# Attention on one core: the keys' low part as two rounds of 32x32 matmuls, placed around the value block at the end of each pair

## The chip, the cores and the metric

The kernel runs on one core of a Trainium2 chip. The metric is the device time of one execution in microseconds (us); the time before is the median of three runs. TensorE's matmuls are called PE in the profile and its weight loads PEld, VectorE is DVE, ScalarE is ACT, GpSimd is POOL, and SyncE, which only starts DMAs here, is SP.

## The reference

One transformer layer with adaptive layer norm, on x of 16 sequences x 512 positions x 256 channels: attention with 16 heads of 16 channels, then a feed-forward part in which a router keeps 4 of 16 blocks of hidden units. The change touches the attention alone:

```
Q, K, V = (h @ Wq + bq), (h @ Wk + bk), (h @ Wv + bv)      # 16 heads of 16 channels
E = (rel_sinusoidal_enc(T, D) @ Wpos + bpos)               # 1023 relative positions
scores_K = einsum('bhqd,bhkd->bhqk', Q, K)
scores_E = rel_to_abs(einsum('bhqd,rhd->bhqr', Q, E))
att = softmax((scores_K + scores_E) / sqrt(dh), axis=-1)
O = einsum('bhqk,bhkd->bhqd', att, V)
```

## The kernel before

Three parts run one after the other: `project` (layer norm, Q, K, V, E, to about 204 us), `attend` (204 to about 1690 us) and `ffn` (to the end).

**How attention is tiled.** A head's queries are taken in 64 steps of 8 per sequence (R = 8, S = 64). Two steps make a pair (u = 0, 1), 16 pairs make a chunk, two chunks a head: 32 pairs a head, 512 in all. The scores of one step are a tile of 128 partitions (4 strips of 32, one for each group g of four sequences) by 512 keys, one PSUM bank. `s_ps` holds two pairs (`half` = 0, 1) of two steps each, so four banks; `o_ps`, the sum over keys of attention times values, has the other four, one for each group g.

**TensorE's work for one pair**, in program order (block at L774 to L846):

1. `values(vb, buf, c)` (L807): one block of 16 f32 matmuls, each with 32 rows (the keys of one of 16 key blocks c, for group g in partitions 32g) and 32 columns, moving 256. Each f32 matmul shows in the profile as two weight loads and two matmuls, 32 and 32 for the block. It reads `pt`, the transposed attention of the chunk before, and adds to `o_ps`. The blocks lag three pairs (LAG) behind the chunk.
2. `scores(...)` (L776): for u = 0 and then 1, three rounds with `stat_e` and `e_shift` and one with `stat_k` and the high part of the keys (`k_rep[.., 0]`), at L780. A round is 4 f16 matmuls of 128 rows x 32 columns, one for each strip, moving 512.
3. The low part of the keys (`k_rep[.., 1]`), L793 to L799: 8 f16 matmuls of 64 rows x 32 columns, moving 512. Step u = 0 uses partitions 0 to 63 and u = 1 uses 64 to 127. The last one raises `s_ready`.

The 64 rows are four sequences x 16 channels. The queries are stored so that the high part of an even step lies in partitions 0 to 63 of `stat_k` and that of an odd step in 64 to 127, and `k_rep[.., 1]` holds the keys' low part in both halves.

**What the other engines do with a pair.** DVE waits for `s_ready` and takes the row maximum (L746); ACT scales it (L708) and does two exponentials (L712), each raising `exp_done`; DVE transposes the result into `pt` (L752) and raises `t_done`. TensorE's scores of pair k + 2 wait for the exponentials of pair k, whose PSUM half they overwrite. POOL builds `stat_k` and `stat_e` for two pairs at a time (L680, L684), in two slots; it waits for `s_ready` of the pairs that used the slot. After a chunk's last value block (`pv_done`) ACT copies `o_ps` out (L718, `o_ready`). SP stores outputs and loads the next head's operands after `o_ready` and `s_ready`.

Nothing but each engine's program order and these semaphores sets the order of the work. `skip_group_check` is set on all the matmuls, and their accumulation flags are written by hand.

Of the kernel before, what the change touches and what calls it, by code (L numbers as in the profile page):

```python
# [29 lines left out]
B, T, D, H = 16, 512, 256, 16  # L30
DH = D // H
# [5 lines left out]
R, S = 8, 64  # L37
G, BG = 4, 4
# [15 lines left out]
def alone(eng, passage):  # L54


    eng.sem_inc(passage, 1)
# [496 lines left out]
def attend(nc, io, scr, keep, sb, pb, sem):  # L554

    CH = 32
    NCH = S // CH
    QS = 4
    SETS = CH // QS
    PAIRS = CH // 2  # L560
    KB = 32
    NC = T // KB
    LAG = 3
    FILL_A, FILL_B = 8, 22
    q_rep, q_shift, k_rep, head_in = keep["q_rep"], keep["q_shift"], keep["k_rep"], keep["head_in"]
# [3 lines left out]
    stat_k = sb("stat_k", [P, 2, QS, G, BG, R], f16)  # L569
# [6 lines left out]
    s_ps = pb("s_ps", [P, 2, 2, T], f32)  # L576
    o_ps = pb("o_ps", [P, G, T], f32)

    v_in = [sem("v_in0"), sem("v_in1")]
    stat_ready = sem("stat_ready")  # L580
    s_ready = sem("s_ready")
    neg_ready = sem("neg_ready")
    shift_ready = sem("shift_ready")
    exp_done = sem("exp_done")
# [7 lines left out]
    passage_pe, passage_pool, passage_sp = sem("passage_pe"), sem("passage_pool"), sem("passage_sp")  # L592

    LOADS = 8
    HP = S // 2
# [3 lines left out]
    with nc.Block() as block:  # L599
# [173 lines left out]

        @block.tensor  # L774
        def _(pe):
            def scores(hp, step, n, slot, half, sets):  # L776

                def strips(u, stat, moving, start, stop):
                    for g in range(G):
                        last_ = nc.tensor.matmul(s_ps[32 * g:32 * g + 32, half, u], stat(g), moving(g),  # L780
                                                 start=start, stop=stop, skip_group_check=True)
                    return last_

                for u in (0, 1):
                    pe.wait_ge(exp_done, n + u + 1)
                    if half == 0 and u == 0:
                        pe.wait_ge(stat_ready, sets)
                    at = S - 1 - step - u
                    for i, (ql, el) in enumerate(((u, 0), (1 - u, 0), (u, 1))):
                        strips(u, lambda g: stat_e[:, slot, 2 * half + u, ql, BG * g:BG * g + BG],  # L790
                               lambda g: e_shift[hp][:, el, at:at + T], i == 0, False)
                    strips(u, lambda g: stat_k[:, slot, 2 * half + u, g], lambda g: k_rep[hp][:, 0, g], False, False)
                for g in range(G):  # L793
                    for u in (0, 1):
                        high = slice(u * BG * DH, (u + 1) * BG * DH)
                        last_ = nc.tensor.matmul(s_ps[32 * g:32 * g + 32, half, u],  # L796
                                                 stat_k[high, slot, 2 * half + u, g], k_rep[hp][high, 1, g],
                                                 start=False, stop=True, skip_group_check=True)
                last_.then_inc(s_ready, 1)  # L799

            def values_begin(n):

                pe.wait_ge(t_done, n * PAIRS + 2)
                pe.wait_ge(o_ready, n + 2)
                alone(pe, passage_pe)

            def values(vb, buf, c):  # L807

                for bl in range(BG):
                    for g in range(G):  # L810
                        rows = slice(KB * g, KB * g + KB)
                        last_ = nc.tensor.matmul(o_ps[32 * bl:32 * bl + 32, g, 0:CH * R], vq[vb][rows, bl, c],  # L812
                                                 pt[buf][rows, :, c * KB + bl * R:c * KB + bl * R + R],
                                                 start=(c == 0), stop=(c == NC - 1), skip_group_check=True)
                if c == NC - 1:
                    last_.then_inc(pv_done, 1)

            pe.wait_ge(fill_ready, FILLS)
            for hh in range(H // 2):
                for hp in (0, 1):  # L820
                    pe.wait_ge(head_in[hp], 16 * LOADS * (hh + 1))
                    pe.wait_ge(e_in[hp], 16 * R * (hh + 1))
                    alone(pe, passage_pe)
                    for cp in range(NCH):
                        for i in range(PAIRS):
                            if i < LAG:
                                values(1 - hp, cp, NC - LAG + i)
                            else:
                                if i == LAG:
                                    if cp:  # L830
                                        pe.wait_ge(v_in[hp], 16 * G * (hh + 1))
                                        alone(pe, passage_pe)
                                    values_begin(hh * (2 * NCH) + (hp * NCH + cp))
                                values(hp if cp else 1 - hp, 1 - cp, i - LAG)
                            sets = hh * (4 * NCH * SETS) + (hp * NCH * SETS + cp * SETS + i // 2 + 1) * 2
                            scores(hp, cp * CH + 2 * i, hh * (2 * S) + (hp * S + cp * CH + 2 * i), i // 2 % 2, i % 2, sets)
            for c in range(NC - LAG, NC):
                values(1, 0, c)
            values_begin(LAST)
            for c in range(NC):  # L840
                values(1, 1, c)
# [456 lines left out]
def program(nc, io, out):  # L1298
# [17 lines left out]
    with ExitStack() as whole:  # L1316
        sb = tools(whole)[0]
        keep = {
            "mods": sb("mods", [P, 6 * KD, B], f32),
            "ident": sb("ident", [P, P], f32),  # L1320
            "bv": sb("bv", [P, KD], f32),
            "wo_hi": sb("wo_hi", [P, KD, D], f16), "wo_lo": sb("wo_lo", [P, KD, D], f16),
            "wr_hi": sb("wr_hi", [P, KD, NBLK], f16), "wr_lo": sb("wr_lo", [P, KD, NBLK], f16),
            "e_shift": [sb(f"e_shift{i}", [P, 2, EW + 1], f16) for i in (0, 1)],
            "e_in": [tools(whole)[2](f"e_in{i}") for i in (0, 1)],
        }
        with ExitStack() as heads:
            sb, _, sem = tools(heads)
            keep.update({
                "q_rep": [sb(f"q_rep{i}", [P, G, T], f16) for i in (0, 1)],  # L1330
                "q_shift": [sb(f"q_shift{i}", [P, 2, B, S], f16) for i in (0, 1)],
                "k_rep": [sb(f"k_rep{i}", [P, 2, G, T], f16) for i in (0, 1)],
                "vq": [sb(f"vq{i}", [P, BG, T // 32, 2 * DH], f32) for i in (0, 1)],
                "probs": sb("probs", [P, 2, 2 * T], f32),
                "o_acc": sb("o_acc", [P, G, R, S], f32),
                "mask_b": sb("mask_b", [P, BG, R], f16),
                "mask_r": sb("mask_r", [P, R], f16),
                "head_in": [sem(f"head_in{i}") for i in (0, 1)],
                "masks_in": sem("masks_in"),
            })  # L1340
            for part in (project, attend):
                with ExitStack() as ctx:
                    part(nc, io, scr, keep, *tools(ctx))
        with ExitStack() as ctx:
            ffn(nc, io, scr, keep, *tools(ctx), out)
# [45 lines left out]
```

## Time and profile before

| | |
|---|---|
| median of 3 runs | 2193.43 us (2193.17 to 2195.12) |
| the profiled execution | 2193.11 us |
| its span, first to last instruction | 2191.3 us, so 1.8 us lie around it |
| granted TensorE clock, mean over the span | 0.982 of full speed |
| attention | 512 pairs, one every 2.85 us |
| PE busy | 2093.7 us (96%) |

The page gives for each engine its busy time; a group of instructions has a line, an engine, output and inputs, shapes, count, busy time and mean time of one. Matmuls are pipelined and their ends are modelled, so for the array the times at which matmuls start say more than their busy time.

### The profile page before, as it was taken

The numbers are of one execution on the slowest core, as the hardware profiler recorded it, in microseconds if no ns is written. First come the engines' busy times: TensorE is split into PE (matmuls) and PEld (weight loads), VectorE is DVE, ScalarE is ACT, GpSimd is POOL, SyncE is SP. The second block draws the span as 40 slices with busy tenths as digits, with TensorE's granted clock in tenths as the row PEclk, the third lists the DMA queues.
The fourth block names the chain that finished last, engine by engine and source line by source line (L and its number), as shares of the span: only waits on it lengthen the run. The fifth ranks groups of instructions, "written<-read, shape, count | busy, mean of one in ns | idle before, by whom it ended". The sixth has DMA issues, their size and how long they took to land. (4 is left out here: it accounts for less than half of the span.)

```text
span 2191.3 us, 95992 instructions
## 1 busy us (share of the span) xinstructions
PE 2093.7 (96%) x41952; PEld 1003.6 (46%) x41968; DVE 1712.2 (78%) x2219; ACT 1109.0 (51%) x2095; POOL 1028.2 (47%) x1339
## 2 busy tenths in 40 slices
PE   7995999999999999999999999999997499999998
PEld 4562333333333333333333333333333266666665
DVE  5774888888888888888888888888885577777775
ACT  3563555555555555555555555555553244444444
POOL 2332666666666666666666666666662000000000
PEclk9997999999999999999999999999999699999999
DMA  5778121232322323123221232212100422222320
GB/s 156 233 238 175 23 51 24 47 48 39 53 24 48 47 38 54 24 48 47 39 53 24 48 48 41 51 24 48 24 14 15 144 68 82 82 82 78 84 86 32
DMA packets 313227, 141.48 MB, mean 65 GB/s; under 512 B 213764, under 2 KB 298372, under 8 KB 312756
## 3 DMA queue, kind: packets, MB, share of 16 engines
q1 hardware_dynamic: 294676, 118.47, 26.3%
q10 hardware_dynamic: 18208, 17.68, 2.7%
q8 instruction: 308, 5.05, 1.0%
q14 instruction: 35, 0.29, 0.0%
HBM read 91.44 MB, written 44.66 MB: 62 GB/s over the span
## 5 line engine op out<-in xcount | busy, mean ns | idle before, releaser
L780 PE MATMUL s_ps<-e_shift,stat_e 128*32 128x512 f16 x12288 | 848.8, 382 | 3.0 <-POOL stat_e L684 3.0
L746 DVE TENSOR_REDUCE neg_max<-s_ps 128x2 f32<-128x1024 f32 x512 | 627.1, 1225 | 246.7 <-PE s_ps L796 246.2
L680 POOL TENSOR_TENSOR stat_k<-q_rep,mask_b 128x128 f16<-128x128 f16 x1024 | 479.0, 499 | 512.4 <-PE s_ps L796 506.6
L712 ACT ACTIVATE probs<-s_ps,shift 128x512 f32<-128x512 f32 x1024 | 647.5, 683 | 48.6 <-ACT shift L708 1.5
L752 DVE STREAM_TRANSPOSE pt<-probs 128x1024 f32<-128x1024 f32 x513 | 633.2, 1234 | 0.0
L684 POOL TENSOR_TENSOR stat_e<-q_shift,mask_r 128x1024 f16<-128x1024 f16 x256 | 484.8, 1894 | 0.0
L780 PEld LDWEIGHTS s_ps<-e_shift,stat_e 128*32 128x32 f16 x12288 | 281.4, 96 | 438.5 <-issue 201.0
L812 PE MATMUL o_ps<-pt,vq 32*32 32x256 f32 x16992 | 393.9, 388 | 26.1 <-DVE pt L741 22.4
L708 ACT ACTIVATE shift<-neg_max 128x2 f32<-128x2 f32 x512 | 104.2, 204 | 617.0 <-DVE neg_max L746 617.0
L780 PE MATMUL s_ps<-k_rep,stat_k 128*32 128x512 f16 x4096 | 398.4, 379 | 0.0
L1049 POOL TENSOR_TENSOR rstd<-vare,half 128x4 f32<-128x4 f32 x16 | 16.1, 1006 | 427.9 <-DVE vare L1091 427.9
L796 PE MATMUL s_ps<-k_rep,stat_k 64*32 64x512 f16 x4096 | 210.0, 387 | 0.0
L812 PEld LDWEIGHTS o_ps<-pt,vq 32*32 32x32 f32 x16992 | 141.6, 103 | 148.2 <-issue 146.4
L780 PEld LDWEIGHTS s_ps<-k_rep,stat_k 128*32 128x32 f16 x4096 | 108.8, 96 | 113.0 <-issue 0.5
L796 PEld LDWEIGHTS s_ps<-k_rep,stat_k 64*32 64x32 f16 x4096 | 57.2, 89 | 218.0 <-issue 218.0
L1259 PE MATMUL f_ps<-w_lo,r_hi 128*128 128x256 f16 x512 | 139.5, 273 | 0.0
L1259 PE MATMUL f_ps<-w_hi,r_lo 128*128 128x256 f16 x512 | 139.5, 273 | 0.0
L1259 PE MATMUL f_ps<-w_hi,r_hi 128*128 128x256 f16 x512 | 139.5, 272 | 0.0
L1012 ACT ACTIVATE r_full<-r_ps,b 128x512 f32<-128x512 f32 x128 | 87.9, 687 | 46.9 <-PE r_ps L1247 29.6
L1145 DVE TENSOR_TENSOR r_lo<-r_full,r_hi 128x512 f16<-128x512 f32 x128 | 81.8, 687 | 27.3 <-ACT r_hi L1014 27.3
L1243 PE MATMUL r_ps<-h_hi,w_hi 128*128 128x512 f16 x256 | 97.6, 381 | 0.8
L1243 PE MATMUL r_ps<-h_lo,w_hi 128*128 128x512 f16 x256 | 97.0, 379 | 0.0
(156 smaller groups left out, 1853.2 us busy)
## 6 DMA issues: line engine op xcount, KB each, us to landing
k_rep<-qk_scratch SPq DMA_DIRECT2D x62, 256.0 KB, 5.2
qk_scratch<-qk SPq DMA_DIRECT2D x96, 128.0 KB
x_in<-in_x SPq DMA_DIRECT2D x19, 512.0 KB, 6.0
o_scratch<-o_acc SPq DMA_DIRECT2D x68, 128.0 KB, 3.6
v_scratch<-v_sb SPq DMA_DIRECT2D x16, 512.0 KB
vq<-v_scratch SPq DMA_DIRECT2D x64, 128.0 KB, 4.4
inv<-inv_scratch SPq DMA_DIRECT2D x32, 256.0 KB
pv<-o_scratch SPq DMA_DIRECT2D x32, 256.0 KB
```

The lines of the kernel that those rows point to most:

```text
L680: last_ = nc.gpsimd.tensor_tensor(stat_k[:, slot, u], q, m, ALU.mult)
L684: nc.gpsimd.tensor_tensor(stat_e[:, slot].rearrange("p u l b r -> p u (l b) r"), q.to_broadcast([P, QS, 2 * B, R]), m.to_broadcast([P, QS, ...
L708: nc.scalar.mul(shift[:, pp], neg_max[:, pp], SOFT).then_inc(shift_ready, 1)
L712: nc.scalar.activation(probs[:, pp, u * T:(u + 1) * T], s_ps[:, pp, u], ACT.Exp, bias=shift[:, pp, u:u + 1], scale=SOFT).then_inc(exp_done, 1)
L746: nc.vector.tensor_reduce(neg_max[:, pp], s_ps[:, pp], AX.X, ALU.max, negate=True)\
L752: nc.vector.transpose(pt[buf][:, at:at + 2, :].rearrange("p u j -> p (u j)"), probs[:, pp])\
L780: last_ = nc.tensor.matmul(s_ps[32 * g:32 * g + 32, half, u], stat(g), moving(g), start=start, stop=stop, skip_group_check=True)
L796: last_ = nc.tensor.matmul(s_ps[32 * g:32 * g + 32, half, u], stat_k[high, slot, 2 * half + u, g], k_rep[hp][high, 1, g], start=False, sto ...
L812: last_ = nc.tensor.matmul(o_ps[32 * bl:32 * bl + 32, g, 0:CH * R], vq[vb][rows, bl, c], pt[buf][rows, :, c * KB + bl * R:c * KB + bl * R ...
L1012: nc.scalar.activation(r_full[:, m % NR], r_ps[:, m % 2], ACT.Relu, bias=b1[:, m:m + 1], scale=1.0 / WS).then_inc(s["relu_ready"], 1)
L1243: nc.tensor.matmul(r_ps[:, m % 2], w[:, k, cols], h[:, k], start=(n == 0), stop=False)
L1259: last_ = nc.tensor.matmul(f_ps[:, t], r[:, k, t * P:(t + 1) * P], w[:, k], start=False, stop=(n == 3 * FT - 1))
```

## The change

`scores` takes the value block as a function `block`. The 8 low matmuls of 64 rows become two rounds of 8 matmuls with 32 rows. The first round uses partitions 0 to 31 for u = 0 and 64 to 95 for u = 1, the second 32 to 63 and 96 to 127. Between the two rounds stands the value block of the next pair, so the value block no longer comes ahead of the scores but inside their end. Both rounds add to the same banks and strips of `s_ps` from different rows of the array; therefore the second waits for a new semaphore `low_begun`, which the last matmul of the first round raises. `s_ready` is now raised by the second round, behind the value block. In `values` the loops are exchanged and the groups come in the order 1, 3, 0, 2. The first value block of all stands ahead of the loop and the last ones behind it; the number of value blocks stays the same.

```diff
-            def scores(hp, step, n, slot, half, sets):
+            def scores(hp, step, n, slot, half, sets, block):
...
-                for g in range(G):
-                    for u in (0, 1):
-                        high = slice(u * BG * DH, (u + 1) * BG * DH)
-                        last_ = nc.tensor.matmul(s_ps[32 * g:32 * g + 32, half, u],
-                                                 stat_k[high, slot, 2 * half + u, g], k_rep[hp][high, 1, g],
-                                                 start=False, stop=True, skip_group_check=True)
-                last_.then_inc(s_ready, 1)
+                def low_round(second, stop):
+                    for g in range(G):
+                        for u in (0, 1):
+                            rows = slice((2 * u + second) * KB, (2 * u + second + 1) * KB)
+                            last_ = nc.tensor.matmul(s_ps[32 * g:32 * g + 32, half, u],
+                                                     stat_k[rows, slot, 2 * half + u, g], k_rep[hp][rows, 1, g],
+                                                     start=False, stop=stop, skip_group_check=True)
+                    return last_
+
+                low_round(0, False).then_inc(low_begun, 1)
+                block()
+                pe.wait_ge(low_begun, n // 2 + 1)
+                low_round(1, True).then_inc(s_ready, 1)
...
             def values(vb, buf, c):
 
-                for bl in range(BG):
-                    for g in range(G):
-                        rows = slice(KB * g, KB * g + KB)
+                for g in (1, 3, 0, 2):
+                    rows = slice(KB * g, KB * g + KB)
+                    for bl in range(BG):
                         last_ = nc.tensor.matmul(o_ps[32 * bl:32 * bl + 32, g, 0:CH * R], vq[vb][rows, bl, c],
...
+            def block(pair):
+                i, n = pair % PAIRS, pair // PAIRS
+                cp, hp, hh = n % NCH, n // NCH % 2, n // (2 * NCH)
+                if i < LAG:
+                    values(1 - hp, cp, NC - LAG + i)
+                    return
+                if i == LAG:
+                    if cp:
+                        pe.wait_ge(v_in[hp], 16 * G * (hh + 1))
+                        alone(pe, passage_pe)
+                    values_begin(n)
+                values(hp if cp else 1 - hp, 1 - cp, i - LAG)
+
             pe.wait_ge(fill_ready, FILLS)
+            block(0)
...
-                            if i < LAG:
-                                values(1 - hp, cp, NC - LAG + i)
-                            else:
-                                if i == LAG:
-                                    if cp:
-                                        pe.wait_ge(v_in[hp], 16 * G * (hh + 1))
-                                        alone(pe, passage_pe)
-                                    values_begin(hh * (2 * NCH) + (hp * NCH + cp))
-                                values(hp if cp else 1 - hp, 1 - cp, i - LAG)
                             sets = hh * (4 * NCH * SETS) + (hp * NCH * SETS + cp * SETS + i // 2 + 1) * 2
-                            scores(hp, cp * CH + 2 * i, hh * (2 * S) + (hp * S + cp * CH + 2 * i), i // 2 % 2, i % 2, sets)
-            for c in range(NC - LAG, NC):
-                values(1, 0, c)
+                            pair = hh * (2 * HP) + (hp * HP + cp * PAIRS + i)
+                            scores(hp, cp * CH + 2 * i, 2 * pair, i // 2 % 2, i % 2, sets, lambda: block(pair + 1))
+            for i in range(1, LAG):
+                block(H * HP + i)
```

## Rows read from the trace of the kernel before

**Rows 1.** The page: span, PE, and three groups (busy, mean ns of one | idle before).
```profile
span 2191.3 us, 95992 instructions
PE 2093.7 (96%) x41952; PEld 1003.6 (46%) x41968; DVE 1712.2 (78%) x2219; ACT 1109.0 (51%) x2095; POOL 1028.2 (47%) x1339
...
L684 POOL TENSOR_TENSOR stat_e<-q_shift,mask_r 128x1024 f16<-128x1024 f16 x256 | 484.8, 1894 | 0.0
...
L812 PE MATMUL o_ps<-pt,vq 32*32 32x256 f32 x16992 | 393.9, 388 | 26.1 <-DVE pt L741 22.4
...
L796 PE MATMUL s_ps<-k_rep,stat_k 64*32 64x512 f16 x4096 | 210.0, 387 | 0.0
```

**Rows 2.** Waits, 300 to 1700 us: who for whom, total us, times, longest.
```profile
PEld s_ps L796 <- issue: 204.4, 481, 0.4
PEld s_ps L780 <- issue: 184.6, 449, 0.4
...
PE o_ps L812 <- DVE pt L752: 2.3, 1, 2.3
```

**Rows 3.** Timeline of one pair, all engines: start, us, what, count [idle before].
```profile
1003.31 0.11 PEld L796 LDWEIGHTS s_ps<-k_rep,stat_k 64*32 64x32 f16 x8 [0.42 <-issue]
1003.32 0.41 PE L796 MATMUL s_ps<-k_rep,stat_k 64*32 64x512 f16 x8
...
1003.65 0.74 PE L812 MATMUL o_ps<-pt,vq 32*32 32x256 f32 x32
1003.80 1.23 DVE L746 TENSOR_REDUCE neg_max<-s_ps 128x2 f32<-128x1024 f32 x1 [0.47 <-PE s_ps L796]
1003.94 1.86 POOL L680 TENSOR_TENSOR stat_k<-q_rep,mask_b 128x128 f16<-128x128 f16 x4 [1.98 <-PE s_ps L796]
1004.32 0.34 PEld L780 LDWEIGHTS s_ps<-e_shift,stat_e 128*32 128x32 f16 x12 [0.41 <-issue]
...
1004.94 1.24 DVE L752 STREAM_TRANSPOSE pt<-probs 128x1024 f32<-128x1024 f32 x1
...
1005.06 0.20 ACT L708 ACTIVATE shift<-neg_max 128x2 f32<-128x2 f32 x1 [1.29 <-DVE neg_max L746]
...
1005.35 1.26 ACT L712 ACTIVATE probs<-s_ps,shift 128x512 f32<-128x512 f32 x2
...
1006.16 0.11 PEld L796 LDWEIGHTS s_ps<-k_rep,stat_k 64*32 64x32 f16 x8 [0.42 <-issue]
```

**Rows 4.** Timeline of PE at 1003.900 us: what is under way, merged, with its count.
```profile
1003.65 0.61 PE L812 MATMUL o_ps<-pt,vq 32*32 32x256 f32 x17
```

**Rows 5.** Value blocks back to back: PE at 1671.43, 1671.44, 1671.47 and 1671.59.
```profile
1671.35 0.48 PE L812 MATMUL o_ps<-pt,vq 32*32 32x256 f32 x13
1671.35 0.49 PE L812 MATMUL o_ps<-pt,vq 32*32 32x256 f32 x14
1671.35 0.52 PE L812 MATMUL o_ps<-pt,vq 32*32 32x256 f32 x16
1671.35 0.61 PE L812 MATMUL o_ps<-pt,vq 32*32 32x256 f32 x17
```

**Rows 6.** The same blocks, weight loads under way at 1671.59, 1671.81 and 1671.99.
```profile
1671.49 0.20 PEld L812 LDWEIGHTS o_ps<-pt,vq 32*32 32x32 f32 x2
...
1671.80 0.10 PEld L812 LDWEIGHTS o_ps<-pt,vq 32*32 32x32 f32 x1
...
1671.99 0.10 PEld L812 LDWEIGHTS o_ps<-pt,vq 32*32 32x32 f32 x1
```

**Rows 7.** Busy time by stretch: PE (count), PEld (count), clock, DMA share, GB/s.
```profile
1671.35:1671.43 0.08, 0.08 (x13) 0.08 (x22) 1.00 0.00 0
...
1671.98:1672.25 0.27, 0.27 (x31) 0.26 (x30) 1.00 0.23 61
```

**Rows 8.** Timeline of the end of attention, at TensorE's last wait for DVE.
```profile
1671.35 2.13 PE L812 MATMUL o_ps<-pt,vq 32*32 32x256 f32 x96
...
1674.34 1.25 DVE L752 STREAM_TRANSPOSE pt<-probs 128x1024 f32<-128x1024 f32 x1
...
1675.70 7.18 PEld L812 LDWEIGHTS o_ps<-pt,vq 32*32 32x32 f32 x305 [2.71 <-issue]
```

**Rows 9.** Timeline of ACT at the turn of a chunk.
```profile
993.16 1.01 ACT L718 COPY o_acc<-o_ps 128x1024 f32<-128x1024 f32 x1 [0.79 <-PE o_ps L812]
994.07 0.21 ACT L708 ACTIVATE shift<-neg_max 128x2 f32<-128x2 f32 x1
```

More of the change, by code:

```diff
@@ L581, in attend @@
     s_ready = sem("s_ready")
+    low_begun = sem("low_begun")
     neg_ready = sem("neg_ready")
```

## The prediction

> **What bounds the kernel now.** I read the page first: PE is busy for 2093.7 of 2191.3 us [rows 1]. Busy time alone does not make it the bound, since ends of matmuls are modelled, so I read who waits for whom during attention [rows 2]. TensorE waits once for DVE, 2.3 us in 1400, and its weight loads otherwise wait for "issue", for no other engine. Then I read the timeline of one pair [rows 3]. Take the first low weight load (1003.31) as time 0 of a pair. The low matmuls start there; the value block starts at 0.34; the next pair's scores start at 1.01 (1004.32); its low part comes at 2.85 (1006.16). So 1.01 us go to low part and value block and 1.84 us to the scores. DVE works 1.23 + 1.24 = 2.47 of 2.85 us and idles 0.47 each time waiting for TensorE [rows 3]. TensorE's stream is the bound, and only the 1.01 us are touched.
>
> **Where the 1.01 us go.** A low matmul takes 0.39, so the last of the eight starts at 0.03 and ends at 0.42 (1003.32 + 0.41 = 1003.73) [rows 1, 3]; from that last start to the next kind of tile are 0.34 - 0.03 = 0.31. A value matmul runs as two passes on its 32x32 tile. The 17th pass to start, the first of the second passes, is under way at 1003.90 and ends at 1004.26; passes last 0.37 [rows 3, 4], so it starts at about 1003.89, 0.24 after the tile's first pass. The last pass starts at 1003.65 + 0.74 - 0.37 = 1004.02, time 0.71, and 1.01 - 0.71 = 0.30 later the scores start. Second passes wait while other tiles' first passes start past them: 16 first passes are out before any second [rows 5].
>
> The Trainium skill, "TensorE: Matmul & The Clock Gate", Part 3, says that matmuls start and end strictly in program order. These rows show another order. By the page's rule 16 tiles of two passes, each second 0.24 behind its first, would take 3.8 us instead of 0.7; I go by the rows.
>
> **A limit that the back-to-back blocks show.** At 1671.35 three value blocks follow each other. The first 13 tiles start within 0.08, 0.006 apart [rows 5, 7]; the 14th starts by 1671.44 and the 16th by 1671.47, slower. A weight load of the 17th tile goes at 1671.59 and its next one at 1671.80, and then none until 1671.99 [rows 6], though the array was free: the second load at 1671.80 follows the start of the 17th tile's first pass, on the same place as the first tile, and the 18th's place is free 0.007 later. The first block's first second pass, the 17th row, started near 1671.59 and ended at 1671.35 + 0.61 = 1671.96 [rows 5]; 0.03 later the loads go on, now two for each tile in 30 loads per 0.26, so 0.017 a tile or 0.0043 an instruction [rows 7]. A block is 64 instructions (32 + 32). I read this as a window of about 64 instructions that is given back in program order, when the oldest has ended, and refilled at 0.0043 an instruction. It explains the slow 14th to 16th tile too: the 16 low instructions ahead of them hold their places until they end, 0.39 after their starts. The skill's same page, header table, gives TensorE a queue depth of 64 with a partial reorder window; the trace agrees with the number.
>
> **The change, part by part**, in the same time.
>
> 1. *Low round one*: 8 matmuls of 32 rows in place of 8 of 64, same moving length. The trace has no f16 matmul of 32 rows. Nearest rows: 0.387 with 64 rows, 0.388 with 32 rows in f32 [rows 1]. I take no difference: starts 0 to 0.03, ends 0.39 to 0.42.
> 2. *The removed change of tile shape*: from last start to next kind 0.31, against 0.24 to the next pass on the same tile, so at least 0.07 of waiting goes; value groups 1 and 3 lie on rows that round one does not use, so all 0.31 of the distance goes: they start at 0.03. The change into the 32x32 shape from the scores replaces the change into 64x32 and the one out of it stays (0.30).
> 3. *Groups 1 and 3* (8 tiles, 0.0065 apart): first passes 0.03 to 0.08, second 0.27 to 0.32, ends 0.64 to 0.69.
> 4. *Group 0* waits for round one's tiles: first passes at about 0.23 to 0.25, second 0.45 to 0.47.
> 5. *Group 2* is the 13th to 16th tile. The window holds 16 low instructions and 12 tiles; it gives room when round one ends, at 0.39 + 0.03 = 0.42, as before. So the last first pass is at about 0.47, its second at 0.71, and by the value block the next scores start at 0.71 + 0.30 = 1.01, as now.
> 6. *Round two*: 16 instructions behind the values. When the values are in (0.48), the oldest unended one is the first second pass of group 1, ending at 0.64. The three instructions of its tile ahead of it have ended, so three of the sixteen fit; 13 come from 0.64 + 0.03 = 0.67 on at 0.0043 each, to 0.67 + 0.06 = 0.73 (0.72 unrounded). The next scores start 0.31 after the last: 1.04.
> 7. *The wait for `low_begun`*: round one ends at 0.42. No row shows TensorE waiting for itself. Nearest: DVE starts 0.07 after TensorE's end (1003.73 to 1003.80) [rows 3], TensorE 0.11 after DVE's (1675.59 to 1675.70) [rows 8]. That gives 0.49 to 0.53, hidden by the 0.67 of step 6. Uncovered it would cost at most 0.11. Queued behind it are round two and the next pair's scores.
> 8. *`s_ready`* moves from 0.42 to 0.73 + 0.39 = 1.12. From TensorE's end to the end of the first exponential are 1005.35 + 0.63 - 1003.73 = 2.25 (half of the two's 1.26) [rows 3], so it is ready at 3.37; the scores of pair k + 2, which wait for it, start at 1.04 + 2.88 = 3.92. 0.5 us of cover is left of 1.2 (1.01 + 2.85 - 2.67). POOL starts 0.21 after `s_ready` and takes 1.86 + 1.89 = 3.75 [rows 1, 3]: 1.12 + 0.21 + 3.75 = 5.08, needed at 1.04 + 2 x 2.88 = 6.80. At the turn of a chunk ACT's copy (1.01) [rows 9] starts about 0.16 after the values' end, 0.71 + 0.37 + 0.16 = 1.24, and ends at 2.25, before the row maximum is ready at 1.12 + 0.07 + 1.23 = 2.42: hidden. SP's stores and loads shift by 0.7 in a head of 92 us.
>
> Sum: 1.04 - 1.01 = +0.03 a pair, x 512 = +15. At the end the last `s_ready` is 0.70 later, and DVE's last transposes, for which TensorE waits there [rows 8], with it: +0.7. Span 2191.3 + 15.7 = 2207.0; with 1.8 around it 2208.8. The profiled run was 2193.1 against a median of 2193.4, so I say 2209. Starts read to 0.01 make +0.02 to +0.04 a pair: 2204 to 2215 is this case's own range.
>
> **Rivals.**
>
> - *The overlap pays* (faster). If the window gave each place back as its own matmul ends, or were much larger, the array would bind values and round two: group 2 at 0.25, its second pass 0.47, round two held by `low_begun` until 0.53, last start 0.55, scores at 0.86: -0.15 x 512 = -77, 2117. A part of it (such as 0.05 a pair, -26, 2168) lies between. For it: the drain removed in step 2. "TensorEngine Tiling (Array Packing)" of the Trainium skill, Key Properties, says that changing the tiling mode drains the engine and that tiles run independently; the 0.31 and 0.30 agree. Against it: the 0.18 without a load before 1671.99, with array tiles free. It decides when round two's last start is below 0.70.
> - *Even* (same). If round two's instructions find room at 0.48 (a window some 13 larger than I count), step 5 binds: 1.01, only the +0.7 stays, 2194.
> - *Blocked behind group 0* (slower). If tiles cannot pass group 0's waiting passes, the loads stop as in rows 6 for 0.19 from 0.23: resume 0.42, seven tiles 0.017 apart, last first pass 0.53, second 0.77, scores 1.07: +0.06, +31, 2224. Rows 5 show passing, but from a block in which no first pass waited.
> - *The wait drains* (much slower). If round two starts only after the values are through, it starts at 1.01 and the scores 0.34 later, at 1.35: +0.34 x 512 = +174, 2367. No row speaks for it: the waits for `exp_done`, met in time, leave no gap.
>
> **How the numbers follow.** A measurement of this kernel tells 0.2%, 4.4 us, from no change. Forecast 0.45; blocked 0.13; the wait drains 0.04; even 0.15; overlap, full or in part, 0.23. Slower is 0.45 + 0.13 + 0.04 = 0.62, same 0.15, faster 0.23. The range takes forecast, blocked (2224, with the read-off of 0.01 on top 2229) and even, and from the overlap the small part down to -0.025 a pair (2180); what is left out is some 0.15 below and 0.05 above.
>
> **What the profile would show.** Right: no gap between round one and the first value load; group 1 and 3 first, then a pause; the last thirteen instructions of round two between 0.67 and 0.73; scores every 2.88. PE's low line twice as many, 8192. Wrong: round two starting at 0.5 (even or overlap), or no start between 0.25 and 0.42 of the third group (blocked), or DVE idle time gone, which would say that the chain of step 8 became the bound.

## The result, and the profile after

The changed kernel takes 2215.57 us (median of 4 runs, 2212.82 to 2216.78) against 2194.27 us for the one before (4 runs). The ratio is 1.0088, 95% interval 1.0073 to 1.0104: slower. The two medians lie 21.3 us apart, a ratio of 1.0097, inside that interval. The forecast was 2209, range 2180 to 2230; the narrower 2204 to 2215 that the prediction calls this case's own range is missed by 0.6 us. The profiled execution took 2212.82 us, with a span of 2211.0 and a mean granted clock of 0.981, which answers to 0.982 before. One of the twelve runs of experiment 1 below took 3006.55 us at a mean granted clock of 0.653, where all other runs show about 0.98, and it is left out of the figures.

The page after, first its totals and then the groups that answer to [rows 1]:

```profile
span 2211.0 us, 104183 instructions
PE 2107.2 (95%) x46048; PEld 1151.9 (52%) x46064; DVE 1712.3 (77%) x2219; ACT 1112.7 (50%) x2095; POOL 1029.8 (47%) x1339
...
L819 PE MATMUL o_ps<-pt,vq 32*32 32x256 f32 x16992 | 552.9, 384 | 27.5 <-DVE pt L742 21.8
L798 PE MATMUL s_ps<-k_rep,stat_k 32*32 32x512 f16 x8192 | 514.7, 383 | 0.3 <-issue 0.3
```

The low part is 8192 matmuls instead of 4096, each as long as before (383 ns against 387). Busy times of the two groups rose by 159 and 305 us although the span rose by 20: the groups now run at the same time, and a group's busy time counts every stretch in which one of its matmuls is under way.

The timeline of one pair after, PE and PEld with the row maximum, answers to [rows 3]. Time 0 of this pair is 1004.50. A second pass is the second of the two matmuls in which an f32 matmul shows.

```profile
1004.50 0.11 PEld L798 LDWEIGHTS s_ps<-k_rep,stat_k 32*32 32x32 f16 x8 [0.42 <-issue]
1004.50 0.41 PE L798 MATMUL s_ps<-k_rep,stat_k 32*32 32x512 f16 x8
1004.53 0.56 PEld L819 LDWEIGHTS o_ps<-pt,vq 32*32 32x32 f32 x32
1004.53 0.83 PE L819 MATMUL o_ps<-pt,vq 32*32 32x256 f32 x28
...
1005.00 0.30 PEld L798 LDWEIGHTS s_ps<-k_rep,stat_k 32*32 32x32 f16 x8
1005.00 0.38 PE L798 MATMUL s_ps<-k_rep,stat_k 32*32 32x512 f16 x1
1005.13 0.41 PE L819 MATMUL o_ps<-pt,vq 32*32 32x256 f32 x2
1005.17 0.39 PE L798 MATMUL s_ps<-k_rep,stat_k 32*32 32x512 f16 x2
...
1005.20 0.37 PE L819 MATMUL o_ps<-pt,vq 32*32 32x256 f32 x1
1005.20 0.40 PE L798 MATMUL s_ps<-k_rep,stat_k 32*32 32x512 f16 x3
1005.53 0.34 PEld L781 LDWEIGHTS s_ps<-e_shift,stat_e 128*32 128x32 f16 x12 [0.23 <-issue]
...
1005.68 1.23 DVE L747 TENSOR_REDUCE neg_max<-s_ps 128x2 f32<-128x1024 f32 x1 [0.47 <-PE s_ps L798]
```

What is to be seen: the value block starts at 0.03, with no gap behind round one. One matmul of round two starts at 0.50, then none until 0.67, where the other seven follow; the last starts at 1005.20 + 0.40 - 0.38 = 1005.22, 0.72. The next scores start at 1.03. Before, they started at 1.01. The row maximum still idles 0.47, so DVE is not the bound.

The order inside the value block shows in what is under way on PE at 1004.755, 1004.900 and 1004.920, and the loads of round two in what is under way on PEld from 1005.0 to 1005.1:

```profile
1004.53 0.59 PE L819 MATMUL o_ps<-pt,vq 32*32 32x256 f32 x12
...
1004.53 0.66 PE L819 MATMUL o_ps<-pt,vq 32*32 32x256 f32 x20
...
1004.53 0.76 PE L819 MATMUL o_ps<-pt,vq 32*32 32x256 f32 x21
...
1005.00 0.10 PEld L798 LDWEIGHTS s_ps<-k_rep,stat_k 32*32 32x32 f16 x2
```

At 0.25 the first passes of groups 1, 3 and 0 are out (12), at 0.40 the second passes of groups 1 and 3 as well (20), and the first pass of group 2 follows only between 0.40 and 0.42 (21). Group 2 lies on the other half of the rows that round one used, and group 0 was out on its half by 0.25. So it was not the array that held group 2. Round one's 16 instructions and the 48 of groups 1, 3 and 0 are 64, and group 2 goes on when round one's oldest matmul has ended, 0.38 after its start. Round two gives the same count: when its first instructions start at 0.50, the oldest matmul that has not ended is the first tile's second pass. That one, the 60 instructions of the other 15 tiles and the 3 of round two that start (two loads and a matmul) are 64.

### The profile page after: what moved, and what is told of

The parts are those of the page before. It is cut to its first block and busy times, and to the rows that moved or that the text cites. A ratio compares the mean times of both kernels' runs of the same rounds, so it can differ in the third digit from the quotient of the medians.

```text
span 2211.0 us, 104183 instructions
## 1 busy us (share of the span) xinstructions
PE 2107.2 (95%) x46048; PEld 1151.9 (52%) x46064; DVE 1712.3 (77%) x2219; ACT 1112.7 (50%) x2095; POOL 1029.8 (47%) x1339
## 3 DMA queue, kind: packets, MB, share of 16 engines
q8 instruction: 340, 5.57, 1.0%
## 5 line engine op out<-in xcount | busy, mean ns | idle before, releaser
L819 PE MATMUL o_ps<-pt,vq 32*32 32x256 f32 x16992 | 552.9, 384 | 27.5 <-DVE pt L742 21.8
L798 PE MATMUL s_ps<-k_rep,stat_k 32*32 32x512 f16 x8192 | 514.7, 383 | 0.3 <-issue 0.3
L798 PEld LDWEIGHTS s_ps<-k_rep,stat_k 32*32 32x32 f16 x8192 | 171.7, 87 | 257.4 <-issue 218.7
L819 PEld LDWEIGHTS o_ps<-pt,vq 32*32 32x32 f32 x16992 | 262.3, 103 | 70.4 <-DVE pt L742 22.0
```

## Experiments

The kernel before, run beside them, had a median of 2193.48 for the first four kernels below (2191.18 to 2204.61) and of 2192.83 for the other four (2190.74 to 2204.18). Experiments 3 to 6 are one run each, so differences of some us in their whole times say little; they are read from their traces. A "period" is the median over attention's 511 distances between the first matmuls of neighbouring pairs: 2.849 before, 2.873 in the change.

**1. Value block first, low part in its old form.**

```diff
-                low_round(0, False).then_inc(low_begun, 1)
                 block()
-                pe.wait_ge(low_begun, n // 2 + 1)
-                low_round(1, True).then_inc(s_ready, 1)
+                for g in range(G):
+                    for u in (0, 1):
+                        high = slice(u * BG * DH, (u + 1) * BG * DH)
+                        last_ = nc.tensor.matmul(s_ps[32 * g:32 * g + 32, half, u],
+                                                 stat_k[high, slot, 2 * half + u, g], k_rep[hp][high, 1, g],
...
```

> The kernel before with one move: each pair's value block stands between the scores' last round and the low part, which keeps its 64-row form and needs no new wait. As many changes of tile shape a pair as before. Theory (a window of about 64 instructions, given back in program order when the oldest has ended): ahead of the block there are now 4 matmuls that end soon instead of the 16 low instructions that hold their places for 0.39 us, so all 16 tiles start 0.007 apart, last first pass 0.11 after the first instead of 0.13; 2.83 us a pair, -9 us, about 2185. Rival (no window; the shape changes alone set the time): 2.85 a pair, no change, 2194. Both: the row maximum waits longer within a pair and nothing waits for it.

Measured: 2198.49, ratio 1.0019 (1.0004 to 1.0034); period 2.848. The expected gain did not come. The timeline of a pair, PE, shows where it went:

```profile
1004.21 0.71 PE L813 MATMUL o_ps<-pt,vq 32*32 32x256 f32 x32
1004.86 0.43 PE L797 MATMUL s_ps<-k_rep,stat_k 64*32 64x512 f16 x8
1005.22 0.83 PE L780 MATMUL s_ps<-e_shift,stat_e 128*32 128x512 f16 x12
```

(The diff is against the changed kernel; `values` has its old order.) The value block did get 0.02 shorter, from its start to the next kind 0.65 instead of 0.67 [rows 3], and the low part 0.02 longer, 0.36 instead of 0.34: its eight matmuls stretch over 0.43 instead of 0.41. The expectation had left out that the low instructions now stand behind 64 value instructions and wait for places themselves. The late start changed hands. This fits the window theory after the fact; by itself it does not prove it, since the rival said no change as well. The ratio's 0.2% is not in the period. Of the 4.0 us between the spans of the two profiled runs (2195.3 and 2191.3), 2.0 are in single late pairs (experiments 7 and 8), 1.1 in a later start of the scores, 1.4 behind the last pair, and the period gives 0.5 back.

**2. The order of the value tiles alone.**

```diff
-                for bl in range(BG):
-                    for g in range(G):
-                        rows = slice(KB * g, KB * g + KB)
+                for g in (1, 3, 0, 2):
+                    rows = slice(KB * g, KB * g + KB)
+                    for bl in range(BG):
```

> The kernel before with only the order of the value tiles changed to that of the change (groups 1, 3, 0, 2 outside, column strips inside). Theory (window): the number of instructions and all 16 tiles' being free are as before, so 2.85 a pair, no change, 2194 within 4. Rival (the order itself costs, as four tiles on one row group start in a row): up to the 0.02 a pair that the change costs, +12, 2206.

Measured: 2193.41, ratio 0.9999 (0.9988 to 1.0010), period 2.847. No cost of the order is seen.

**3. Both rounds ahead of the value block.**

```diff
                 low_round(0, False).then_inc(low_begun, 1)
-                block()
                 pe.wait_ge(low_begun, n // 2 + 1)
                 low_round(1, True).then_inc(s_ready, 1)
+                block()
```

> The changed kernel with the value block behind both low rounds: round one, wait, round two, values. Time 0 is round one's first weight load. Both theories: round one ends at 0.42, round two starts 0.07 to 0.11 later, at 0.49 to 0.53. Theory (window): 32 low instructions leave room for 8 value tiles, 4 more come when round one ends, and the last 4 only when round two has ended, at 0.95 to 1.00; second passes to 1.24, next scores at about 1.54, so 3.38 us a pair, about 2475 in all. Rival (no window): all tiles are through their first pass by 0.77, second 0.98, next scores at 1.28, 3.12 a pair, about 2343.

Measured: 2451.65, period 3.347. The timeline of TensorE in one pair, time 0 at 1005.34; the first line is what was under way at 1005.60, when only round one had started:

```profile
1005.34 0.41 PE L798 MATMUL s_ps<-k_rep,stat_k 32*32 32x512 f16 x8
...
1005.34 0.91 PE L798 MATMUL s_ps<-k_rep,stat_k 32*32 32x512 f16 x16
1005.84 0.11 PEld L798 LDWEIGHTS s_ps<-k_rep,stat_k 32*32 32x32 f16 x8 [0.39 <-PE s_ps L798]
...
1005.93 0.98 PE L819 MATMUL o_ps<-pt,vq 32*32 32x256 f32 x32
...
1006.84 0.34 PEld L781 LDWEIGHTS s_ps<-e_shift,stat_e 128*32 128x32 f16 x12 [0.41 <-issue]
```

The wait that was disputed shows bare here: round one ends at 0.41 (its end is modelled) and round two's first load starts at 0.50. TensorE's wait for its own matmul costs 0.09 us beyond that end. The next scores start at 1.50, near the 1.54 of the window and far from the 1.28 without one. The whole is 23 us below the expected 2475, most of it by the period, 3.35 instead of 3.38.

**4. The first eight value tiles shortened.** Groups 1 and 3 move 128 instead of 256; half of their output is left out, and `o_ps` is preset to 1.

```diff
+                        k = CH // 2 if g in (1, 3) else CH
-                        ... o_ps[32 * bl:32 * bl + 32, g, 0:CH * R] ... pt[buf][rows, :, ...]
+                        ... o_ps[32 * bl:32 * bl + 32, g, 0:k * R] ... pt[buf][rows, 0:k, ...]
```

> The changed kernel with the value matmuls of groups 1 and 3 moving 128 instead of 256 (the other half of their output is left out). The first eight tiles end at about 0.43 instead of 0.64; nothing else changes. Theory (window given back in order): round two has its places by 0.49 and is all out by 0.57 instead of 0.72; the next scores are then set by group 2's second passes, 0.71 + 0.30 = 1.01 instead of 1.03: 2.85 a pair, 2203. Rival (round two cannot pass group 2's waiting second passes, which start at 0.63 to 0.70): group 2 is as before, so round two comes at 0.67 to 0.72 as before and the time stays at 2213.

Measured: 2200.01, period 2.847, as expected (2.85). PE in one pair, time 0 at 1005.13:

```profile
1005.16 0.83 PE L820 MATMUL o_ps<-pt,vq 32*32 32x128 f32 x28
1005.64 0.44 PE L798 MATMUL s_ps<-k_rep,stat_k 32*32 32x512 f16 x8
1005.76 0.45 PE L820 MATMUL o_ps<-pt,vq 32*32 32x256 f32 x4
1006.14 0.83 PE L781 MATMUL s_ps<-e_shift,stat_e 128*32 128x512 f16 x12
```

All eight of round two start from 0.51 on, ahead of group 2's four second passes, and the scores follow at 1.01. Group 2 was left as it was, so it had not been what held round two. What was shortened are the oldest tiles, and round two uses the same rows of the array as they do. Whether it waited for those tiles themselves or for places is told by the next experiment, which leaves them as they are.

**5. and 6. Fewer instructions in front of round two.** Of group 2's four tiles, two are left out in the one kernel and all four in the other (with their part of the output; `o_ps` is preset to 1 as in experiment 4).

```diff
-                    for bl in range(BG):
+                    for bl in range(BG if g != 2 else 2):
```

> The changed kernel with two of group 2's four value tiles left out (that part of the output is missing), 8 instructions fewer in a block. Theory (window of 64, given back in order): of round two's 16 instructions 3 + 8 = 11 fit at about 0.50 and 5 come from 0.67 to 0.69, last one 0.03 earlier than in the change; next scores at 1.00, 2.84 a pair, 2.03 us x 8 less, about 2197. Rival (a fixed delay of round two behind the first second passes, whatever the number): 3 early and 13 late as before, 2.87 a pair, 2213.

Measured: 2191.03, period 2.840. Round two in one pair, time 0 at 1003.45; the first line is what was under way on PEld up to 1004.10:

```profile
1003.95 0.10 PEld L798 LDWEIGHTS s_ps<-k_rep,stat_k 32*32 32x32 f16 x6
...
1003.95 0.40 PE L798 MATMUL s_ps<-k_rep,stat_k 32*32 32x512 f16 x5
1004.08 0.41 PE L819 MATMUL o_ps<-pt,vq 32*32 32x256 f32 x2
1004.12 0.40 PE L798 MATMUL s_ps<-k_rep,stat_k 32*32 32x512 f16 x3
1004.45 0.83 PE L781 MATMUL s_ps<-e_shift,stat_e 128*32 128x512 f16 x12
```

Five matmuls start at 0.50 and three at 0.67. Groups 1 and 3 are as in the change, so their tiles were free for round two at 0.50 there too. Eleven instructions are five pairs of load and matmul and one more load; in the change, three are one pair and one load, and one matmul was early. Eight instructions fewer in front let eight more through. The scores start at 1.00 as computed. The whole, one run, is 6 us below the expected 2197: the period accounts for 17 us of the distance to the change's profiled run, the shorter blocks behind the loop and fewer late pairs for the rest.

> The changed kernel with group 2's four value tiles left out, 16 instructions fewer in a block. Theory (window): all of round two fits at once and starts 0.08 after round one's end, at 0.50 to 0.53; next scores 0.31 after its last start, at 0.84 to 0.87: 2.69 to 2.71 a pair, 2120 to 2130. Rival (fixed delay): round two at 0.67 to 0.72, 2.87 a pair, 2213.

Measured: 2110.33, period 2.682. Time 0 at 1004.82:

```profile
1004.82 0.41 PE L798 MATMUL s_ps<-k_rep,stat_k 32*32 32x512 f16 x8
1004.85 0.81 PE L819 MATMUL o_ps<-pt,vq 32*32 32x256 f32 x24
1005.32 0.41 PE L798 MATMUL s_ps<-k_rep,stat_k 32*32 32x512 f16 x8
1005.66 0.34 PEld L781 LDWEIGHTS s_ps<-e_shift,stat_e 128*32 128x32 f16 x12 [0.23 <-ACT probs L713]
```

All of round two starts from 0.50 on, held only by the wait, and the scores at 0.84. This is the full overlap of what is left, with 16 instructions fewer than the whole work has. How much of the 0.19 a pair is the overlap and how much the quarter of the value work that is gone, no run here separates. The last line names the exponentials as what released the score loads, because they came last there. Its idle time of 0.23 is that of the change, where nothing was waited for, and the scores start 0.31 after round two's last start as before, so the exponentials cost nothing yet.

**7. and 8. Without the loads of later heads**, in the kernel before and in the change. From the third head on the scores use the first two heads' operands.

```diff
-                    load_head(sp, scr, keep, h + 2, hp)
-                    load_positions(sp, scr, e_shift[hp], h + 2, e_in[hp])
+                    sp.sem_inc(head_in[hp], 16 * LOADS)
+                    sp.sem_inc(e_in[hp], 16 * R)
```

> The kernel before without the loads of later heads' queries, keys and positions: from the third head on the scores are computed from the first two heads' operands; the semaphores are raised by hand. Theory (fetch): the few pairs of attention that are 0.2 to 1.5 us late are those in which TensorE's instructions arrive late behind these loads, so what the pairs take over the common period, 4.8 us before of which 1.9 in the first pair, falls to about 2.5: 2191. Rival (stalls of their own, without the loads): unchanged, 2193.5.

> The changed kernel without the same loads. Theory (fetch): its 16 more instructions a pair make the late pairs more and longer (9.8 us over the common period of 2.873 against 4.8 before), and without the loads this falls to about 2.5 as well: 2206 to 2208 against 2191 for the one before without loads, a distance of 13 to 16 (511 x 0.024 = 12 and the end) instead of 22. Rival (stalls come from the number of instructions or from the order, not from the loads): the distance stays about 20.

Measured: 2191.60, ratio 0.9986 (0.9971 to 1.0001), and 2206.48, ratio 1.0058 (1.0039 to 1.0077). The distance is 14.9 us, within the 13 to 16 expected. For the kernel before, the interval of the ratio takes in 1, so its whole time alone does not tell the theory from its rival; the traces do. First and last start of the score matmuls, one line each for the kernel before, the change, and the two without loads (min/median/max ns, then first and last start):

```profile
L780 PE MATMUL s_ps<-e_shift,stat_e x12288: 377/380/634, 208.5 to 1670.5; 128*32 128x512 f16 x199
```

```profile
L781 PE MATMUL s_ps<-e_shift,stat_e x12288: 376/380/634, 210.0 to 1689.3; 128*32 128x512 f16 x199
```

```profile
L780 PE MATMUL s_ps<-e_shift,stat_e x12288: 377/380/634, 208.8 to 1668.1; 128*32 128x512 f16 x199
```

```profile
L781 PE MATMUL s_ps<-e_shift,stat_e x12288: 377/380/631, 209.3 to 1681.4; 128*32 128x512 f16 x199
```

Attention's pairs take 1462.0 before and 1479.3 in the change, 17.3 more; without the loads 1459.3 and 1472.1, 12.8 more. The periods, 2.849 and 2.873, are the same with and without loads. So 4.5 of the 17.3 go with the loads. They lie in single late pairs. The 511 distances added up, less 511 periods, are 4.8 us before and 9.8 in the change; without the loads they are 2.2 and 2.6, nearly all of it in the first pair. Behind the first pair, six pairs before and nine in the change are over 0.1 us late, all of them among the third to sixth of a head's 32, when the loads run. Without the loads it is none and one.

Why they are late shows in the change at 1145 us, on PEld and PE, while SP's loads of keys and positions run:

```profile
1145.99 1.34 SPq L77 DMA_DIRECT2D e_shift<-e_scratch  x2
1146.92 0.15 PEld L819 LDWEIGHTS o_ps<-pt,vq 32*32 32x32 f32 x9 [1.24 <-issue]
1146.92 0.43 PE L819 MATMUL o_ps<-pt,vq 32*32 32x256 f32 x6 [0.76 <-issue]
```

In the middle of a value block, where nothing is waited for, TensorE's weight loads sit idle for 1.24 us and its matmuls for 0.76. The DMA engines are busy (their row for 40 slices of 1145.5 to 1147, in tenths, reads `9997999998999999999989989989799999938995`). The program has 8191 more instruction rows, and its instruction queue moved 340 packets and 5.57 MB instead of 308 and 5.05. That TensorE's instructions came late from memory behind the loads is my reading of this; the runs show only that the stalls go when the loads go. Nor is it shown that 16 more instructions a pair make more of them. With no more instructions a pair than the kernel before, the same sum is 6.8 us in experiment 1, 3.3 in experiment 2 and 7.7 in experiment 6; with as many as the change, it is 5.4 in experiment 3. The sums of 6.8 and more, experiment 4's 8.7 among them, all belong to kernels with low matmuls behind the value block, and no run tests that by itself. Each sum is from one profiled run.

## Why the prediction was right

Step by step, against the timeline after:

- *Bound*: TensorE's stream, as said. That its loads wait for "no other engine" left out a row of the view of [rows 2], `PEld s_ps L780 <- ACT probs L712: 13.2, 32, 0.4`. These 32 waits are 0.41 each, as long as the idle time before the scores elsewhere (0.41 in [rows 3]), so they cost nothing more.
- *Steps 1 to 3*: as said. Round one starts at 0 to 0.03 and lasts as before; the value block starts at 0.03.
- *Steps 4 and 5*: group 0 starts by 0.25 and group 2 waits until 0.41 (said: 0.23 to 0.25, and room at 0.42), and the last second pass starts at 1005.20, time 0.70 (said: 0.71).
- *Step 6*: said were three instructions at 0.48, thirteen from 0.67 to 0.72, scores at 1.04. Seen: one load and matmul and one more load at 0.50, the others from 0.67, last start 0.72, scores at 1.03. I had rounded 0.72 + 0.31 up. Experiments 4, 5 and 6 confirm the mechanism by moving its two causes separately, when the oldest ends and how many instructions stand in front. Experiment 1 missed its expected gain, and fits only after the fact.
- *Step 7*: bounds 0.07 to 0.11, measured 0.09 (experiment 3); in the change it ends at 0.50, under the 0.67 of step 6. Covered, as said.
- *Step 8*: `s_ready` is raised at 1005.20 + 0.40 = 1005.60, time 1.10 (said: 1.12). Nobody was starved; DVE's idle time before the row maximum stays 0.47.

*The sum* had +0.03 x 512 = 15 and +0.7. Measured, in the profiled runs: 511 x 0.024 = 12.3 for the period, 5 for late pairs (the pairs take 9.8 us over the common period instead of 4.8), 1.5 because attention starts later (210.0 against 208.5), 0.9 at the end: 19.7. The period was put 3 us too high. The late pairs are the term that the prediction did not have; what makes more of them in the change stays open (experiments 7 and 8). The later start is no effect of the change as far as the runs show: the same first start is at 208.8, 209.3, 209.4 and 209.6 in experiments 7, 8, 2 and 1. So the forecast is near partly by luck: a term too large and terms left out partly cancel. Its difference of +15.6 compares with 19.7 in the profiled runs and 21.3 between the medians, and the forecast of 2209 is 6.6 us low.

*The rivals*: "even" fails on the gap from 0.50 to 0.67. "Blocked behind group 0" fails on the block's last load, which starts at 1004.53 + 0.56 - 0.10 = 1004.99, time 0.49 (with a last first pass at 0.53 it would be at 0.55 or later), and on the scores, which do not come at 1.07. "The wait drains" fails on 0.09. "The overlap pays" is false of this kernel, because of the window; experiment 6 shows that the array and the wait leave room for it with 12 of the 16 tiles (scores at 0.84, where the rival had 0.86 with all of them). The Trainium skill says in "TensorEngine Tiling (Array Packing)", Key Properties, that changing the mode drains the engine. The trace agrees: some 0.3 from last start to the next kind, in each of the two changes that are left. The drain that was saved was real, and the scores still start 0.02 later.

The rule that matmuls start strictly in order ("TensorE: Matmul & The Clock Gate" of the Trainium skill, Part 3) is again not what the rows show: in experiment 4 round two's eight matmuls start at 1005.64 while four second passes of value matmuls ahead of them in the program start at 1005.76. The header table of the same page of the Trainium skill gives a queue depth of 64. The trace agrees: the instructions from the oldest unended one on count 64 in the change, and in experiment 5 eight instructions fewer in front moved eight more forward.

No version that keeps the work whole beats the kernel before: experiments 1 and 2 come out at 1.0019 and 0.9999, and experiment 3 at 2451.65 us.

## What to carry to other kernels

Where many small tiles run at once on TensorE, count instructions ahead of the one that matters, loads and both passes of f32 matmuls included: here 64 were in the window, and a place came back only when the oldest had ended, some 0.37 to 0.40 us after its start. Splitting a matmul in two for a better fit on the array costs places even where the array has room; find the limit in the trace as a stretch with idle tiles and no load, which ends just after an old matmul's end, and test it by shortening the oldest work or by leaving out a known number of instructions.

## What the runs showed of the hardware that I had not expected

- Late pairs: in the midst of a block, with nothing to wait for, TensorE's weight loads stood still for 1.24 us and its matmuls for 0.76, while DMA loads kept the DMA engines busy. The time over the common period was 4.8 us before and 9.8 in the change, and 2.2 and 2.6 without the loads.
- TensorE's wait for a semaphore that its own matmul raises cost 0.09 us beyond that matmul's modelled end (experiment 3).
- In experiment 1 the limit moved to the neighbour: the value block gained 0.02 us and the low part behind it lost 0.02.
